# Two graph networks and two expert layers: edge lists built inside row passes, expert results cleaned where they are made

**Profile.** How to read it: one execution, slowest core, us unless ns; L and a number is a source line. 1 busy time by engine, 2 the same in 40 slices (tenths; PEclk the granted TensorE clock), 3 DMA queues, 4 the chain that set the end, 5 groups by cost and what they waited for, 6 DMA issues and landing times. The chain is left out here.

```text
span 6994.7 us, 110709 instructions
## 1 busy us (share of the span) xinstructions
PE 5554.1 (79%) x24818; PEld 4340.9 (62%) x24819; DVE 4379.7 (63%) x11020; ACT 2355.0 (34%) x7943; POOL 4320.0 (62%) x4554
## 2 busy tenths in 40 slices
PE   4788888788888849957878887787878499999993
PEld 3566666666666626645666666555556477777772
DVE  5777777566666737566777774555556445555457
ACT  3444444422222213334444444222222133332320
POOL 0777777377777320046777774777773477777771
PEclk9788888788888769977777778777776699999985
DMA  5555555655555222224444443444442222222246
GB/s 189 144 147 149 146 149 143 187 144 145 146 145 145 69 86 73 75 75 131 132 134 132 133 132 113 131 133 131 133 131 65 69 56 56 56 53 53 56 53 193
DMA packets 471276, 809.74 MB, mean 116 GB/s; under 512 B 100846, under 2 KB 285669, under 8 KB 470544
## 3 DMA queue, kind: packets, MB, share of 16 engines
q0 software_dynamic: 200032, 468.97, 27.8%
q1 hardware_dynamic: 217744, 288.52, 12.9%
q10 hardware_dynamic: 53296, 50.09, 2.2%
HBM read 704.92 MB, written 103.53 MB: 116 GB/s over the span
## 5 line engine op out<-in xcount | busy, mean ns | idle before, releaser
L1223 POOL DMA_INDIRECT g_ring<-table,g_idx x3328 | 3148.0, 946 | 1045.3 <-issue 978.7
L1309 PE MATMUL g_po<-g_ring,g_M 128*128 128x257 f32 (+3 forms) x8832 | 2628.4, 452 | 567.1 <-DVE g_ring L1387 355.9
L1309 PEld LDWEIGHTS g_po<-g_ring,g_M 128*128 128x128 f32 x8832 | 1807.0, 237 | 1212.0 <-DVE acc L1342 457.8
L1342 DVE TENSOR_TENSOR acc<-acc,g_po 128x257 f32 (+2 forms) x3328 | 1403.2, 422 | 523.5 <-PE g_po L1309 339.0
L1223 POOL DMA_INDIRECT g_ring<-tab_s,g_idx x1088 | 1026.9, 944 | 352.2 <-issue 325.4
L1281 PEld LDWEIGHTS g_pe<-er,g_MT 128*128 128x128 f32 x6720 | 950.0, 222 | 365.1 <-issue 339.1
L1281 PE MATMUL g_pe<-er,g_MT 128*128 x6720 | 937.4, 275 | 248.0 <-DVE g_z L1369 180.7
L1259 ACT ACTIVATE g_ring<-g_ring 128x32 f32<-128x32 f32 (+1 forms) x3328 | 773.0, 321 | 6.8
L1349 DVE TENSOR_TENSOR g_MT<-g_row,g_pc 128x512 f32<-128x512 bf16 (+1 forms) x986 | 743.8, 755 | 11.2 <-DMA g_row<-e1locals 6.1
L1365 DVE TENSOR_TENSOR g_z<-g_ring,g_pe 128x32 f32<-128x32 f32 (+2 forms) x552 | 102.2, 185 | 988.1 <-DMA g_ring<-table,g_idx 609.5
L1324 DVE TENSOR_TENSOR g_M<-g_pc,e1dst_cols 128x512 f32<-128x512 f32 x848 | 581.5, 687 | 5.5 <-ACT g_pc L1235 5.5
(11 more groups left out here) (393 smaller groups left out, 4913.1 us busy)
## 6 DMA issues: line engine op xcount, KB each, us to landing
g_row<-e1locals SPq DMA_DIRECT2D x424, 256.0 KB, 3.5
g_ring<-table,g_idx POOLq DMA_INDIRECT x3328, 2.8
g_row<-e2locals SPq DMA_DIRECT2D x138, 256.0 KB
y_dram<-v_ys SPq DMA_DIRECT2D x64, 384.0 KB
g_ring<-tab_s,g_idx POOLq DMA_INDIRECT x1088, 2.4
m_y<-y_dram ACTq DMA_DIRECT2D x16, 896.0 KB, 11.7
s_hT<-turned_x ACTq DMA_DIRECT2D x94, 128.0 KB
m_y<-y_dram SPq DMA_DIRECT2D x12, 896.0 KB, 11.1
```

Of the source, the lines that this page charges most:

```text
L1223: pool.indirect_dma_start(out=ring[:, r, k, 0:width], out_offset=None, in_=table, in_offset=bass.IndirectOffsetOnAxis(ap=idx[:, r, k:k + 1 ...
L1309: pe.matmul(ps_o[k][:, 0:nr], M[:, r % MB, k, :], ring[:, r, k, 0:nr], start=True, stop=True).then_inc(s_main, 1)
L1342: v.tensor_tensor(a, a, ps_o[k][:, 0:nr], ALU.add).then_inc(s_add, 1)
```

**Starting point.**

| what | before |
|---|---|
| time, median of 3 runs | 6990.22 us (6985.14 to 6995.85) |
| profiled execution: own time, span | 6996.39 us, 6994.7 us |
| TensorE busy | 79% of the span |
| VectorE busy | 63% |
| GpSimd busy | 62% |
| ScalarE busy | 34% |
| sweep behind the experts, first gather to last VectorE instruction | 3026.76 to 3164.48 us |
| one batch of eight tiles in that sweep (on VectorE) | 17.3 us |
| last addition of the experts ends | 3022.07 us |
| idle of VectorE in each batch of the first sweep | about 2.5 us |

**Task.**

```python
# x: rows; _layernorm over the features stands ahead of each block
probs = softmax(x @ gate_w + gate_b); idx = argmax(probs); prb = probs[idx]
pos   = position of the row among the rows of its expert
kept  = pos < C                              # C = 977 slots for each of 8 experts
buf[idx * C + pos] = x * kept                # 7,816 slots of 256 features
y     = relu(buf @ w1 + b1) @ w2 + b2        # per expert
out   = y[slot] * prb * kept
out   = nan_to_num(out, nan=0, posinf=1e4, neginf=-1e4)
x     = x + out
...
# graph attention, over edges sorted by destination
a   = exp(e - max(e)[dst]) / sum(exp)[dst]
rst = segment_sum(feat[src] * a, dst)
```

**Patch.**

- The stage `make_columns` becomes a class `Columns`, whose steps are called inside a sweep: VectorE's small steps one by one between the statistics and the normalizations of the tiles, GpSimd's gathers beside them, the splitting behind batch 5's statistics, TensorE's transposes behind units 17 and 21, and the copies out of PSUM in the last turns. The first list is made within the first sweep (`a1_`), the second within the last (`r2_`), whose normalization moves from VectorE to ScalarE.
- `route` scatters each row straight from its place in `acc`, with the gate's probability as a 257th column, in place of staging copies of seven tiles.
- `experts` scales its results by that column on ScalarE, cleans them on VectorE, one unit behind the additions, and stores the cleaned ones; the sweep `b1_` only gathers and adds.

```diff
+class Columns:
+    def rows(self, v, st):                 # a generator: one small step of make_columns for each next()
+        ...
+    def locals(self, v, st):
+        Q = self.e.Q
+        v.wait_ge(self.s_gath, 16 * Q)
+        for side in range(2):
+            st(v.tensor_copy(self.loc[:, :, side, :], self.edges[:].rearrange("p q (e s) -> p q s e", s=2)[:, :, side, :]))
+        st.wait()
+        for q in range(Q):
+            st(v.tensor_scalar(self.loc[:, q, 1, :], self.loc[:, q, 1, :], self.base[:, q:q + 1], None, ALU.subtract))
+        st.wait()
+        v.tensor_copy(self.short[:], self.loc[:, :, 1, :]).then_inc(self.s_local, 1)
+
+    def turn(self, pe, side):
+        Q = self.e.Q
+        if side == 0:
+            pe.wait_ge(self.s_local, 1)
+        else:
+            pe.wait_ge(self.s_taken, 1)
+        for q in range(Q):
+            mm = pe.transpose(self.block(q), self.loc[:, q, side, :], self.K.ident[:])
+        if side == 0:
+            mm = pe.transpose(self.block(Q)[0:Q, :], self.tid[:], self.K.ident[:])
+        mm.then_inc(self.s_turned, 1)
+
+    def take(self, v, side):
+        e, Q = self.e, self.e.Q
+        v.wait_ge(self.s_turned, side + 1)
+        if side == 0:
+            v.tensor_copy(self.ids_i[:], self.block(Q)[0:Q, :]).then_inc(self.s_ids, 1)
+        cols = (e.src_cols, e.dst_cols)[side]
+        for q in range(0, Q, 4):
+            n = min(4, Q - q)
+            ins = v.tensor_copy(cols[:, q * P:(q + n) * P], self.ps[:, q // 4, 0:n * P])
+        ins.then_inc(self.s_taken, 1)
...
 def sweep(...):
                 def fetched(b):
...
-                    st(v.tensor_scalar(zb, got, FMAX, 10000.0, ALU.is_gt, ALU.mult))
-                    st(v.tensor_scalar(lb, got, -FMAX, 10000.0, ALU.is_lt, ALU.mult))
-                    st(v.tensor_scalar(fb, got, 0.0, 0.0, ALU.mult, ALU.is_equal))
-                    st.wait()
-                    st(v.tensor_tensor(zb, zb, lb, ALU.subtract))
-                    c.hold(v, *st.point())
-                    st(v.copy_predicated(zb, fb, got))
-                    st.wait()
-                    st(v.tensor_tensor(rows, rows, zb, ALU.add))
+                    st(v.tensor_tensor(X[:, ts, :], X[:, ts, :], y[:, b % GOT, 0:n], ALU.add))
...
                         st(v.bn_stats(stats[:, t, :], row(X, t)))
+                        next(listing, None)
...
                             v.tensor_scalar(row(acc, t), row(X, t), rstd[:, t:t + 1], shift[:, t:t + 1], ALU.mult, ALU.add).then_inc(s_rows, 1)
+                            next(listing, None)
...
                         if b < BATCHES:
                             variance(b)
+                        if columns is not None and b == 4:
+                            for _ in listing:
+                                pass
+                        elif columns is not None and b == 5:
+                            columns.locals(v, st)
+                        elif columns is not None and b >= 6:
+                            columns.take(v, b - 6)
...
                     product(u)
+                    if columns is not None and u in (17, 21):
+                        columns.turn(pe, (u - 17) // 4)
...
-                def shared(b):
-                    ts = tiles_of(b, BATCH)
-                    c.hold(act, s_got[b % GOT], sum(len(tiles_of(x, BATCH)) for x in range(b % GOT, b + 1, GOT)) * 16)
-                    for j, t in enumerate(ts):
-                        act.activation(y[:, b % GOT, j, :], y[:, b % GOT, j, :], ACT.Copy, scale=K.share[:, t:t + 1]).then_inc(s_share, 1)
...
 def route(c, K, lg, gate_b, acc, slot_rows):
...
-                    v.tensor_copy(idx[:, s], send[:, at(j * C, C)]).then_inc(s_stage, 1)
-                    v.tensor_copy(stage[:, s], H[:, at(j * C, C), :]).then_inc(s_stage, 1)
...
+                for t in range(T):
+                    pool.indirect_dma_start(out=slot_rows, out_offset=bass.IndirectOffsetOnAxis(ap=idx[:, t:t + 1], axis=0),
+                                            in_=acc[:, t, 0:D + 1], in_offset=None, bounds_check=SLOTS - 1,
+                                            oob_is_err=False).then_inc(s_sent, 16)
...
 def experts(...):
...
+                def shared(u, s):
+                    c.hold(act, s_kept, u + 1)
+                    c.hold(act, s_ys, (u + 1) * 4)
+                    for t in range(4):
+                        act.activation(ys[:, s, t, :], ys[:, s, t, :], ACT.Copy, scale=shares[:, at(u * 4 + t)]).then_inc(s_share, 1)
...
+                def clean(u, s):
+                    v.wait_ge(s_share, (u + 1) * 4)
+                    if u >= 2:
+                        v.wait_ge(s_store[s], (u // 2) * 16)
+                    for half in range(2):
+                        got, zb = ys[:, s, 2 * half:2 * half + 2, :], z[:, s, 2 * half:2 * half + 2, :]
+                        if u or half:
+                            v.wait_ge(s_clean, u * 2 + half)
+                        fix(v.tensor_scalar(zb, got, FMAX, None, ALU.is_gt))
+                        fix(v.tensor_scalar(fine, got, 0.0, 0.0, ALU.mult, ALU.is_equal))
+                        fix.wait()
+                        fix(v.scalar_tensor_tensor(zb, got, -FMAX, zb, ALU.is_lt, ALU.subtract))
+                        fix.wait()
+                        fix(v.tensor_scalar(zb, zb, -10000.0, None, ALU.mult))
+                        c.hold(v, *fix.point())
+                        v.copy_predicated(zb, fine, got).then_inc(s_clean, 1)
...
                             for _ in range(SORT_STEP):
                                 next(sorting, None)
+                        if u:
+                            clean(u - 1, 1 - s)
...
 def build(nc, a, out):
...
-        sweep(c, "a1_", K, acc, X, layer=0, table=table8, keep=turned_x, clear=slot_rows, dve_norm=True)
-        make_columns(c, K, e1)
+        sweep(c, "a1_", K, acc, X, layer=0, table=table8, keep=turned_x, clear=slot_rows, dve_norm=True,
+              columns=Columns(K, e1))
...
-        sweep(c, "r2_", K, acc, X, sums=1, weights=a["L1_ffn_W_gat"], out=hg[:, :, 0:16], dve_norm=True)
-        gate_tables(c, K, hg, a["gate_att"], tab_s, ad)
         with ExitStack() as lists:
             e2.columns(c, lists)
-            make_columns(c, K, e2)
+            sweep(c, "r2_", K, acc, X, sums=1, weights=a["L1_ffn_W_gat"], out=hg[:, :, 0:16], columns=Columns(K, e2))
+            gate_tables(c, K, hg, a["gate_att"], tab_s, ad)
```

More of the change, by code:

```diff
@@ L589, in _ @@
                     send1.finish(pool)
[L592 to L601, removed]
-        sb = lambda n, sh, dt=F32: c.sb(name + n, sh, dt, ctx)
[L603 to L631, removed]
-                    st.wait()
[L633 to L637, removed]
-                st.wait()
[L639 to L698, removed]
@@ new lines, with __init__, place, block @@
+class Columns:
+    def __init__(self, K, e):
+        self.K, self.e = K, e
+    def place(self, c, ctx):
+        name, Q = self.e.name, self.e.Q
+        sem = lambda x: c.sem(name + x)
+        self.s_dve, self.s_rows, self.s_turned, self.s_ids, self.s_io, self.s_k, self.s_taken = (
+            sem(x) for x in ("dve", "rows", "turned", "ids_", "io", "k", "taken"))
+        self.s_short, self.s_local = sem("short"), sem("local")
+        self.s_gath = c.dma_sem(name + "gath")
+        sb = lambda n, sh, dt=F32: c.sb(name + n, sh, dt, ctx)
+        self.k_i = sb("k_i", [P, Q], I32)
+        self.first_i, self.last_i = sb("first_i", [P, T], I32), sb("last_i", [P, T], I32)
+        self.first, self.last, self.some, self.num = (sb(x, [P, T]) for x in ("first", "last", "some", "num"))
+        self.cum, self.shift, self.junk = sb("cum", [P, T]), sb("shift", [P, T]), sb("junk", [P, 2, T])
+        self.kf, self.tk, self.dk, self.row_f, self.base, self.tid, self.past = (
+            sb(x, [P, Q]) for x in ("kf", "tk", "dk", "row_f", "base", "tid", "past"))
+        self.row_i, self.ids_i = sb("row_i", [P, Q], I32), sb("ids_i", [Q, P], I32)
+        self.edges, self.loc = sb("edge_rows", [P, Q, 2 * P], I32), sb("loc", [P, Q, 2, P])
+        self.short = sb("short", [P, Q, P], BF16)
+        self.ps = c.ps(name + "ps", [P, -(-(Q + 1) // 4), 512], ctx)
+    def block(self, q):
+        return self.ps[:, q // 4, (q % 4) * P:(q % 4 + 1) * P]
+    def gather(self, pool):
+        e, Q = self.e, self.e.Q
+        pool.iota(self.k_i[:], [[P, Q]], base=0, channel_multiplier=1).then_inc(self.s_k, 1)
+        pool.wait_ge(self.s_rows, 1)
+        for q in range(Q):
+            pool.indirect_dma_start(
+                out=self.edges[:, q, :], out_offset=None, in_=e.dram.rearrange("(r p) e -> r (p e)", p=P),
+                in_offset=bass.IndirectOffsetOnAxis(ap=self.row_i[:, q:q + 1], axis=0)).then_inc(self.s_gath, 16)
+    def rows(self, v, st):
+        K, e, Q = self.K, self.e, self.e.Q
+        start = e.start
+        v.wait_ge(self.s_k, 1)
+        st(v.tensor_copy(self.kf[:], self.k_i[:]))
```

(134 more changed lines are left out.)

72 lines of the change are left out of this document (26 added, 46 removed).

**Outcome.** The edit saved 1.6% of the run time.

| | before | after |
|---|---|---|
| time, median of 4 runs | 6989.74 us (6985.14 to 6995.85) | 6882.16 us (6879.97 to 6889.43) |
| profiled execution: own time, span | 6996.39 us, 6994.7 us | 6883.85 us, 6882.1 us |

The ratio is 0.9844 with an interval of 0.983 to 0.9859: 107.6 us less. The forecast was 6893 us, with 6872 to 6920 us as the range.

What follows compares the result with a forecast made beforehand. The prediction took the kernel to be bound by stages that follow one another behind barriers. Its terms, -25 - 32 - 45 + 7 - 2 = -97 us, gave 6893 us, range 6872 to 6920 us.

Steps and rivals of the forecast that it cites:

- The first list: Stage between first sweep and first attention goes, 34.9 us; 10 us return inside the sweep, leaving -25 us.
- The return: List work coming back inside the two sweeps, some 15 us on VectorE each, part hidden: 10 us and 6 us.
- The second list: Last list's stage of 36.0 us goes with its tile numbers' round trip; 6 us return in the sweep: -32 us.
- The sweep behind the experts: Sweep after the experts: 34 us off five batches and some 11 us ahead of the first, -45 us.
- the pace of the batches: In the sweep after the experts, batches fall from 17.3 to about 10.5 us, 34 us over five.
- eight gathers at 1.25 us each: In the sweep after the experts, the gathers make 10 us a batch once the 8.6 us of cleaning go.
- The experts: Expert stage: only the last unit shows its scaling and cleaning, ahead of the last store, +7 us.
- TensorE would not notice: In the experts, cleaning of 4.3 to 6 us a unit fits VectorE's 7.90 us idle, so TensorE is not delayed.
- the rival in which 16 units grow: In the experts, VectorE's sorting and cleaning outlast TensorE's unit: 7 us each, 112 us, 7005 us; slower 0.02.
- The scatter: Routing: scattering without staging copies gives -2 us; 49 scatters at GpSimd's pace stay.

**Why the prediction was nearly right, and which terms were off.**

The forecast was 6893 us, a sum of -97 us; 6882.16 us was measured, -107.6 us (ratio 0.9844, interval 0.983 to 0.9859).

**The main cause.** Two stages that had the core to themselves went into sweeps in which their engines had idle time, and the cleaning of the experts' results went from a sweep that VectorE's work paced into a stage that TensorE paced. The lists are worth about three quarters of the gain. With the lists alone moved, the kernel took 6915.35 us, 79.8 us less than before (ratio 0.9895, 0.9879 to 0.9912). With the changes to routing, experts, clearing and the sweep behind them alone it took 6965.25 us, 29.9 us less (0.9954, 0.9938 to 0.9971). The two add up to 109.7 us, which agrees with 107.6 within their intervals. VectorE's busy time hardly fell (4379.7 to 4375.4 us): the gain is waiting, not work.

**The first list: -25 us forecast, -41.7 us in the profiles.** The forecast was 34.9 us gone and 10 us back as a longer sweep. The stretch between the sweep's last step on VectorE and the attention fell by 39.6 us (41.75 to 2.19): I had left out the wait ahead of the stage's first instruction, 7.8 us (144.35 to 152.13), of which 3.1 us still pass between the sweep and the attention's first gather: about 5 us. The return was mis-sized as well: the list adds 4.2 us to the first sweep (79.39 us with the list apart, 83.55 with it), since VectorE's small steps go into its idle time and TensorE stops for only 0.81 us. And the sweep lost 6.3 us by a cause that I had not seen. ScalarE clears the slots ahead of its first square root; issuing those eight transfers took 18.11 us in pieces of 1,024 bytes and takes 8.38 in runs of 8,224. With the slots cleared in pieces of 1,028 bytes, and nothing else changed, the issue took 29.99 us and the first sweep 105.79 in place of 83.55 (one run), so the clearing does stand on the path.

**The second list: -32 us forecast, -37.0 us, and 8.7 us more at the end of the kernel.** Its stretch fell by 45.8 us (58.88 to 13.06), against 38 in the forecast; the last sweep grew by 8.8 us (73.14 to 81.93), against 6. With its normalization left on VectorE it took 87.04 us (one run). With the second list alone back in its own stage the kernel took 6935.98 us, so that list is worth 46.7 us, not 32. A part of this was no term of the forecast: in the last turn of the gate's attention, where TensorE is busy nearly without a gap, the granted clock of the first 59.5 us was 0.50 before and 0.59 in the mean after; with the second list alone back in its own stage it was 0.50 again. The stretch to the mixing fell from 57.29 to 48.55 us. Why the clock follows the list's place, the runs don't show.

**The sweep behind the experts: -45 us forecast, -38.7 us (137.72 to 98.99).** The mechanism was right: without the five cleaning steps alone the kernel before took 6965.64 us, 29.5 us less, and that sweep 106.38 us. The first addition, with the scaling and cleaning ahead of it, came 23.5 us behind the first gather and comes 11.8 us behind it now: 11.7 us less, against 11 in the forecast. The term that was mis-sized is the pace of the batches: 34 us forecast for five of them, 26.2 measured. Of the 7.8 us between, 5.2 come from a batch that takes 11.5 us as a mean and not 10.5, and 2.6 from the batches of before, whose five took 83.9 us and not five times 17.3. I had put eight gathers at 1.25 us each, as they run when VectorE is idle. One gather in each batch takes 2.24 to 2.99 us and not 0.95: the one that starts while VectorE adds two operands from SBUF (2.29 us). GpSimd issues the gathers without a pause, and eight take 11.5 us so.

**The experts: +7 us forecast, +12.2 us (5.11 to 17.31).** That TensorE would not notice held: from first to last addition 441.37 us before and after, and the rival in which 16 units grow (7005 us) fell. VectorE's idle time ahead of the third unit's first addition shrank from 7.90 to 2.14 us, and later to 0.71. But the cleaning runs one unit behind, so not one but two units are cleaned behind the last addition, 5.7 us each, one after the other. The tail was forecast for one.

**The scatter: -2 us forecast, -2.3 us measured.**

The terms that I put too low (first list by 16.7 us, second by 5, clock by 8.7) outweigh those that I put too high (sweep behind the experts by 6.3, experts' tail by 5.2). Another 3.7 us went back outside these stretches: 3.1 in the first attention and the sweep behind it and 2.0 ahead of the first sweep, less a little over 1 elsewhere. These terms divide the 112.6 us between the two profiled executions; the medians lie 107.6 us apart. That the forecast came within 11 us is in part luck, since the misses cancel.

**What to carry to other kernels.**

Work that has a stage to itself costs the stage, barriers and first and last waits included (39.6 and 45.8 us here, where the rows gave 34.9, from the list's first instruction to the attention's first gather, and 36, from the list's first instruction to its last); inside a pass whose engines wait it cost 4.2 and 8.8, the second with the normalization moved to ScalarE. Before work is moved into the idle time of an engine, ask how far behind it runs: what lags one unit is paid for two units at the end. When the engine that paces a stage is relieved, price the next one with its neighbours running, not idle.

**What the runs showed of the hardware that I had not expected.**

- A DMA issued by ScalarE holds ScalarE up by how it is cut: for eight transfers of nearly the same bytes 8.38 us in runs of 8,224 bytes a partition, 18.11 us in pieces of 1,024, 29.99 us in pieces of 1,028. The Trainium skill, "DMA: Bandwidth & Descriptors", section "How a descriptor splits into AXI transactions", says that the first bus transaction of a descriptor which doesn't start on a 256-byte boundary begins at the boundary below, and that the unused bytes still cost. The rise from 18.11 to 29.99 us, with pieces that mostly start off such a boundary in memory, has the same direction, and the transfers too took longer to land (a median of 22.8 us from issue, against 11.1 with pieces of 1,024 bytes and 10.2 with the long runs). Whether that is the reason no run shows.
- GpSimd's issue of an indirect gather took 0.95 us, and 2.24 to 2.99 us when it started within VectorE's addition of two operands in SBUF, in each of the five batches that had gathers left to issue. The Trainium skill, "SBUF — State Buffer", section "Who interferes with whom", says that a VectorE instruction with two inputs in SBUF contends with a GpSimd instruction that reads SBUF. The trace agrees: a gather reads its row numbers from there, and those that start outside the additions keep to 0.94 to 0.99 us. With the cleaning left out of the kernel before, one gather in each addition took 1.89 to 2.94 us as well. Two operands are not the only case: in the kernel before, gathers beside the cleaning's comparisons, which have one operand in SBUF, took 1.38 to 1.76 us. No run took the addition away, so this rests on the order in time.
- TensorE's granted clock in the last turn was 0.50 in the four profiled kernels that make the second list in its own stage, and 0.56 to 0.59 in the four that make it in the sweep (means of the turn's first 59.5 us, in which TensorE was busy for 58.8 us or more). In all eight the clock was 1.00 in a stretch of 42 us ahead, and TensorE then stood idle for 7.1 to 8.9 us. What decides between the two stays open.
